# Pre-LN attention and MoE on eight cores: x brought in turned form by its own transfer, key scaling moved behind the rotation

### What is the reference?

```python
def _L0_attn_ref(x, Wqa, Wqb, Wkva, Wkvb, Wout, bout):      # B 4, S 512, E 128, H 16, KVH 4, D 8
    q = (x @ Wqa @ Wqb).reshape(b, s, H, D)
    kv = (x @ Wkva @ Wkvb).reshape(b, s, KVH, D, 2)
    k, v = (kv[..., 0], kv[..., 1])
    q, k = _rope(q), _rope(k)
    scores = jnp.einsum('bqhd,bkhd->bhqk', q, repeat(k)) * scale     # causal
    w = jax.nn.softmax(scores, axis=-1)
    return jnp.einsum('bhqk,bkhd->bqhd', w, repeat(v)).reshape(b, s, E) @ Wout + bout

x = x + _L0_attn_ref(_layernorm(x, axis=-1), ...)
x = x + _L0_ffn_ref(_layernorm(x, axis=-1), ...)            # top 2 of 8 experts, each with LoRA
```

### What was edited?

x comes to each core a second time, with features on partitions (x_turned, 256 KB), as the first transfer of the same queue that brings x. x_t is written by that transfer; the transposes, their fillers and ScalarE's copies are gone, and keep_warm at the start does nine products instead of eight. Keys are rotated with the unscaled tables, and their sum is multiplied by rstd afterwards. Queries are handled as before.

```diff
@@ -96,7 +96,7 @@
     return slice(blocks[0], blocks[-1] + 1, step), len(blocks)
 
 
-def bass_preln_attention_moe(nc, x, w_a, w_big, rows, tables, y):
+def bass_preln_attention_moe(nc, x, x_turned, w_a, w_big, rows, tables, y):
     with ExitStack() as ctx:
         def sb(name, shape, dt=F32):
             return ctx.enter_context(nc.sbuf_tensor(name, shape, dt))
@@ -144,11 +144,12 @@
         ve1 = sb("ve1", [P, KT])
         rstd1 = sb("rstd1", [P, KT])
         x_t = sb("x_t", [P, S])
-        rope_k = sb("rope_k", [P, KT, 1, 2 * D])
+        rope_k = tab[:, TAB_K:TAB_Q].rearrange("p (t o c) -> p t o c", t=KT, o=1)
         rope_q = sb("rope_q", [P, KT, 1, 2 * D])
         rot_ka, rot_kb = sb("rot_ka", [P, KT, G, D]), sb("rot_kb", [P, KT, G, D])
         rot_qa, rot_qb = sb("rot_qa", [P, 2, KT, HG, D]), sb("rot_qb", [P, 2, KT, HG, D])
         rk = sb("rk", [P, KT * G, D])
+        rk_plain = sb("rk_plain", [P, KT, G * D])
         rq = sb("rq", [P, QT * H, D])
         rest_k = sb("rest_k", [P, KT * G, D])
         rest_q = sb("rest_q", [P, QT * H, D])
@@ -255,9 +256,10 @@
         wa_summed, wkv_full, wq_full, wkv_done, wq_done = (sem(n) for n in ("wa_summed", "wkv_full", "wq_full", "wkv_done", "wq_done"))
         const_full, const_done = sem("const_full"), sem("const_done")
         bn1_done, stats1, eps1_done, rstd1_done = sem("bn1_done"), sem("stats1"), sem("eps1_done"), sem("rstd1_done")
-        xt_full, xt_done = sem("xt_full"), sem("xt_done")
+        xt_in = sem("xt_in")
         kv_full, q_full = sem("kv_full"), sem("q_full")
         rope_scaled, rot_k, rot_q, rk_done, rq_done = (sem(n) for n in ("rope_scaled", "rot_k", "rot_q", "rk_done", "rq_done"))
+        rk_turned = sem("rk_turned")
         k_high, rest_k_done, k_mid, k_low, k_repeated = (sem(n) for n in ("k_high", "rest_k_done", "k_mid", "k_low", "k_repeated"))
         q_high, rest_q_done, q_mid, q_low = (sem(n) for n in ("q_high", "rest_q_done", "q_mid", "q_low"))
         q_repeated = [sem("q_repeated0"), sem("q_repeated1")]
@@ -289,6 +291,7 @@
         @block.sync
         def _(sp):
 
+            sp.dma_start(x_t[:, :], x_turned).then_inc(xt_in, 16)
             sp.dma_start(x_sb[:, 0:2, :], x[:, 0:2, :]).then_inc(x_in[0], 16)
             sp.dma_start(x_sb[:, 2:KT, :], x[:, 2:KT, :]).then_inc(x_in[1], 16)
             sp.wait_ge(tab_in, 16)
@@ -341,7 +344,7 @@
 
             nc.gpsimd.tensor_scalar(centre_ext[:, 0:E], ident_f[:, :], -1.0 / E, None, ALU.add).then_inc(centre_done, 1)
             nc.gpsimd.memset(centre_ext[:, E:E + 1], 1.0 / E).then_inc(centre_done, 1)
-            pool.wait_ge(xt_done, 2)
+            pool.wait_ge(xt_in, 16)
             pool.wait_ge(tab_in, 16)
             nc.gpsimd.tensor_scalar(xb_t[:, :, :, :], x_t[:, :].rearrange("p (t c q) -> p t c q", t=QT, q=HALF)[:, :, 0:4:3, :],
                                     tab[:, TAB_BOUT:TAB_COLS], None, ALU.add).then_inc(centre_done, 1)
@@ -411,10 +414,6 @@
 
             act.wait_ge(wa_in, 16)
             nc.scalar.activation(wa_scaled[:, :], wa[:, 0:P], ACT.Copy, scale=-1.0 / E, accum_out=wa_less[:, :]).then_inc(wa_summed, 1)
-            for half in range(2):
-                act.wait_ge(xt_full, half + 1)
-                nc.scalar.activation(x_t[:, 2 * half * P:2 * (half + 1) * P], bank(half)[:, 0:2 * P], ACT.Copy).then_inc(xt_done, 1)
-
             act.wait_ge(wkv_full, 1)
             nc.scalar.activation(wqkv[:, P:P + 2 * G * D], bank(6)[:, 0:2 * G * D], ACT.Copy).then_inc(wkv_done, 1)
             act.wait_ge(wq_full, 1)
@@ -589,10 +588,6 @@
             last.then_inc(parts_padded, 1)
 
 
-            dve.wait_ge(rstd1_done, 1)
-            nc.vector.tensor_tensor(rope_k[:, :, 0, :], tab[:, TAB_K:TAB_Q].rearrange("p (t c) -> p t c", t=KT),
-                                    rstd1[:, :].rearrange("p (t o) -> p t o", o=1).to_broadcast([P, KT, 2 * D]), ALU.mult)\
-              .then_inc(rope_scaled, 1)
             def scale_query_table():
                 dve.wait_ge(rep_full, 1)
                 nc.vector.tensor_tensor(rope_q[:, :, 0, :].rearrange("p (t e) c -> p t e c", e=2),
@@ -668,17 +663,21 @@
                 dve.wait_ge(k_full, 1)
                 nc.vector.tensor_copy(k_t[:, 0, keys], bank(K_BANK).bitcast(BF16)[:, keys]).then_inc(k_copied, 1)
 
-            dve.wait_ge(rope_scaled, 1)
             dve.wait_ge(kv_full, 1)
             by_cos(k_src, rope_k, rot_ka[:, :, :, :])
             by_sin(k_src, rope_k, rot_kb[:, :, :, :], 0)
             by_sin(k_src, rope_k, rot_kb[:, :, :, :], 1).then_inc(rot_k, 1)
             dve.wait_ge(rot_k, 1)
-            nc.vector.tensor_tensor(rk[:, :, :], rot_ka[:, :, :, :].rearrange("p t h d -> p (t h) d"),
-                                    rot_kb[:, :, :, :].rearrange("p t h d -> p (t h) d"), ALU.add).then_inc(rk_done, 1)
+            nc.vector.tensor_tensor(rk_plain[:, :, :], rot_ka[:, :, :, :].rearrange("p t h d -> p t (h d)"),
+                                    rot_kb[:, :, :, :].rearrange("p t h d -> p t (h d)"), ALU.add).then_inc(rk_turned, 1)
+            dve.wait_ge(rk_turned, 1)
+            dve.wait_ge(rstd1_done, 1)
+            nc.vector.tensor_tensor(rk[:, :, :].rearrange("p (t h) d -> p t (h d)", t=KT), rk_plain[:, :, :],
+                                    rstd1[:, :].rearrange("p (t o) -> p t o", o=1).to_broadcast([P, KT, G * D]), ALU.mult)\
+              .then_inc(rk_done, 1)
             scale_query_table()
             key_high()
-            dve.wait_ge(rope_scaled, 2)
+            dve.wait_ge(rope_scaled, 1)
             dve.wait_ge(q_full, 1)
             by_cos(q_src[0], rope_q, rot_qa[:, 0, :, :, :])
             key_rest()
@@ -1069,14 +1068,9 @@
                     nc.tensor.matmul(bank(warm_bank)[:, 0:cols], nc.const_aps.tensor(1.0, [P, P], BF16),
                                      nc.const_aps.tensor(1.0, [P, cols], BF16), start=True, stop=True)
 
-            keep_warm(8, HEAD_WARM)
+            keep_warm(9, HEAD_WARM)
             pe.wait_ge(ident_done, 1)
-            for half in range(2):
-                pe.wait_ge(x_in[half], 16)
-                for i in range(2):
-                    last = nc.tensor.transpose(bank(half)[:, i * P:(i + 1) * P], x_sb[:, 2 * half + i, :], ident_f[:, :])
-                last.then_inc(xt_full, 1)
-                keep_warm(1, HEAD_WARM)
+
             def join_weights(rows_of, cols, out, ready):
 
                 nc.tensor.matmul(out[:, 0:cols], wa[rows_of, 0:P], wa[rows_of, P:P + cols], start=True, stop=False)
@@ -1086,7 +1080,7 @@
             pe.wait_ge(wa_summed, 1)
             join_weights(slice(QL, QL + KVL), 2 * G * D, bank(6), wkv_full)
             keep_warm(1, HEAD_WARM)
-            pe.wait_ge(xt_done, 2)
+            pe.wait_ge(xt_in, 16)
             pe.wait_ge(wkv_done, 1)
             for t in range(KT):
                 last = nc.tensor.matmul(kv_ps[:, t, :], x_t[:, t * P:(t + 1) * P], wqkv[:, P:P + 2 * G * D], start=True, stop=True)
@@ -1290,11 +1284,12 @@
         key_of.append(key)
         query_of.append(query)
 
-    in_maps = [{**shared, "x": np.ascontiguousarray(x[core // 2][key_of[core % 2]]), "tables": tables[core % 2]}
-               for core in range(CORES)]
+    xs = [np.ascontiguousarray(x[core // 2][key_of[core % 2]]) for core in range(CORES)]
+    in_maps = [{**shared, "x": xs[core], "x_turned": np.ascontiguousarray(xs[core].transpose(2, 1, 0).reshape(E, S)),
+                "tables": tables[core % 2]} for core in range(CORES)]
     nc = bacc.Bacc("TRN2", target_bir_lowering=False, num_devices=CORES)
     args = [nc.dram_tensor(k, in_maps[0][k].shape, F32, kind="ExternalInput").ap()
-            for k in ("x", "w_a", "w_big", "rows", "tables")]
+            for k in ("x", "x_turned", "w_a", "w_big", "rows", "tables")]
     y = nc.dram_tensor("y", (P, QT, E), F32, kind="ExternalOutput").ap()
     bass_preln_attention_moe(nc, *args, y)
     results = run_bass_kernel_spmd(nc, in_maps, core_ids=list(range(CORES))).results
```

### What did one profiled run look like?

The page is one execution under the profiler, slowest core; times in us unless marked ns, Lnnn a source line. Parts: engine busy times, 40 slices in busy tenths (PEclk is TensorE's granted clock), DMA queues, the critical chain, the costliest instruction groups (busy, mean ns, idle before and its releaser), DMA issues.

```text
span 48.5 us, 1517 instructions; the slowest of 8 cores (47.2 to 48.5 us)
## 1 busy us (share of the span) xinstructions
PE 43.0 (89%) x592; PEld 28.9 (60%) x594; DVE 29.7 (61%) x102; ACT 26.2 (54%) x61; POOL 16.6 (34%) x65
## 2 busy tenths in 40 slices
PE   3999999987998968899999999999799699999900
PEld 1336369753525735466785867985646468889700
DVE  2207620869829999898979744404095896559130
ACT  0913510325299544997978997952356724940000
POOL 3989898000182567045442632400014000000000
DMA  0381154940000000000000000000000000000012
GB/s 0 65 281 46 27 65 140 384 179 24 0 0 0 0 7 14 0 7 0 14 0 0 0 14 0 0 20 0 0 0 0 0 0 0 0 14 0 0 33 75
DMA packets 1128, 1.71 MB, mean 35 GB/s; under 512 B 128, under 2 KB 992, under 8 KB 1120
## 3 DMA queue, kind: packets, MB, share of 16 engines
q1 hardware_dynamic: 720, 1.32, 8.9%
q10 hardware_dynamic: 400, 0.28, 1.9%
HBM read 1.47 MB, written 0.13 MB: 33 GB/s over the span
## 4 chain that ended last, share of the span: by engine, by line
PE 80%; ACT 8%; DVE 3%; issue 3%; DVEq 1%
PE ps L1069 17%; PE ps L1041 11%; PE ps L1217 7%; PE ps L919 5%; PE ps L1007 5%; PE ps L984 5%; PE ps L1209 4%; PE ps L1224 3%; PE ps L1062 2%; PE ps L1092 2%; PE ps L1082 2%; ACT probs L486 2%; PE ps L1077 2%; ACT q_max_t L464 2%; PE ps L945 1%
## 5 line engine op out<-in xcount | busy, mean ns | idle before, releaser
L705 DVE TENSOR_REDUCE neg_max<-ps 128x2 f32<-128x512 f32 (+3 forms) x16 | 12.2, 818 | 1.8 <-PE ps L991 1.8
L1069 PE MATMUL ps<-const-bfloat16-1.0 128*128 128x512 bf16 x30 | 10.7, 463 | 1.0 <-PEq L1295 0.8
L486 ACT ACTIVATE probs<-ps 128x1024 f32<-128x1024 f32 (+1 forms) x12 | 10.3, 885 | 0.7 <-PE ps L1015 0.6
L1041 PE MATMUL ps<-probs,v_aug 128*32 128x64 f32 (+2 forms) x256 | 5.9, 235 | 0.0
L1069 PEld LDWEIGHTS ps<-const-bfloat16-1.0 128*128 128x128 bf16 x32 | 3.4, 114 | 3.5 <-issue 2.4
L1041 PEld LDWEIGHTS ps<-probs,v_aug 128*32 128x32 f32 x256 | 4.7, 109 | 1.0 <-issue 0.3
L984 PE MATMUL ps<-k_t,q_t 64*128 64x256 bf16 (+3 forms) x32 | 4.2, 301 | 0.3 <-ACT probs L486 0.2
L919 PE MATMUL ps<-ident_b,q_parts 128*128 128x128 bf16 x32 | 3.8, 222 | 0.6 <-ACT q_t L456 0.4
L1007 PE MATMUL ps<-q_max_t,k_t 64*128 64x128 bf16 (+1 forms) x72 | 4.0, 224 | 0.0
L1217 PE MATMUL ps<-u_t,wbig 128*128 128x256 f32 x16 | 3.8, 381 | 0.0
L919 PEld LDWEIGHTS ps<-ident_b,q_parts 128*128 128x128 bf16 x32 | 2.1, 97 | 2.7 <-ACT q_t L456 0.9
(11 more groups left out here) (153 smaller groups left out, 79.1 us busy)
## 6 DMA issues: line engine op xcount, KB each, us to landing
wbig<-w_big SPq DMA_DIRECT2D x1, 902.0 KB, 7.0
x_sb<-x SPq DMA_DIRECT2D x2, 128.0 KB, 3.2
tab<-tables ACTq DMA_DIRECT2D x1, 112.5 KB, 3.3
wa<-w_a ACTq DMA_DIRECT2D x1, 96.0 KB, 3.3
row_sb<-rows SPq DMA_DIRECT2D x1, 68.0 KB, 5.1
y<-y_sb SPq DMA_DIRECT2D x1, 64.0 KB, 1.6
y<-y_sb ACTq DMA_DIRECT2D x1, 64.0 KB, 1.6
```

What stands on the lines that cost most here:

```text
L486: nc.scalar.activation(probs[:, g, :, UNIT_PLACES[u], :], score_banks(("exp", g, u))[:, :, 0:n].rearrange("p i (s c) -> p i s c", c=P), AC ...
L705: last = nc.vector.tensor_reduce(neg_max[:, g, block, :], score_banks(("max", g, u))[:, :, at:at + (block + 1) * P], AX.X, ALU.max, negate ...
L1041: last = nc.tensor.matmul(pv_ps[32 * h:32 * h + 32, :].rearrange("p (t q) -> p t q", q=HALF) [:, first:last_block + 1:step, :], v_aug[:, j ...
L1069: nc.tensor.matmul(bank(warm_bank)[:, 0:cols], nc.const_aps.tensor(1.0, [P, P], BF16), nc.const_aps.tensor(1.0, [P, cols], BF16), start=Tr ...
```

### What were the times without the change?

| what | value |
|---|---|
| time, median of 3 runs | 51.39 us (50.3 to 51.46) |
| the profiled execution's own time | 50.3 us |
| its span on the slowest core (8 cores: 47.2 to 48.5) | 48.5 us |
| granted TensorE clock, all cores | 1.000 |
| TensorE matmul busy | 43.0 us, 89% |
| VectorE busy | 29.7 us, 61% |
| ScalarE busy | 26.2 us, 54% |
| GpSimd busy | 16.6 us, 34% |
| share of TensorE in the chain that ended last | 80% |
| DMA | 1.71 MB, mean 35 GB/s |

### What was expected?

A nearly unbroken TensorE chain was taken to set the end: 1.71 us removed, 0.43 added, 1.28 gained at the joined weights, some 0.3 lost to half speed, leaving 1.0 us; likeliest 50.4 us, range 49.9 to 51.3.

### Faster or slower?

New time over old: 1.049, so slower.

The changed kernel is slower: 53.15 us median (52.58 to 54.52, 12 runs) against 50.91 us (50.3 to 51.46, 12 runs), a ratio of 1.049 with a 95% interval of 1.0443 to 1.0538. In the seven executions of 52.58 to 53.26 us the slowest core's span was 50.7 to 51.5, against at most 48.5 in the profiled kernel before.

What follows compares the result with a forecast made beforehand.

Steps and rivals of the forecast that it cites:

- the work removed was on the chain: Head of the TensorE chain, 4.33 to 6.04 us: two pairs of transposes and their fillers removed, 1.71 us; ninth filler adds 0.43.
- 1.0 us of it reaches the end: Of 1.28 us gained at the joined weights, some 0.3 is lost at half speed; rotated queries move from 10.11 to about 9.1.
- the step to full speed: TensorE was taken to run at half speed until about 6.7 us, before and after the change alike.
- the key scaling added on VectorE hides: Before the rotated queries: scaling rotated keys adds about 0.29 us, hidden in VectorE's 0.55 us of idling.
- nothing forbids an earlier start: Head: TensorE isn't waiting for data, x's first half is there at 3.85 us, so joined weights can start at about 4.76.
- the deviation was to end near 7.4 us: Statistics at the head: rstd ends near 7.4 us instead of 6.48, before TensorE asks for it near 7.9.
- The 0.9 us for the extra bytes: Transfer ahead of the statistics' x: 256 KB more cost about 0.9 us at 281 GB/s, the busiest early slice's rate.
- unlikely slow end: Transfers add 2.2 us at 115 GB/s, the deviation holds back query products, the speed step is late: about 52.2 us; slower, 0.07.
- to come at the same time: TensorE's step from half to full speed stays at about 6.7 us, so part of the key-value products runs slow, some 0.3 us.

### Why was the prediction wrong?

**Measured cause.** The change made the chip 4.9% slower, because at its head TensorE was left idle for 0.6 to 1.9 us on seven of eight cores and then ran at half speed. The pair of kernels that tells it has the same transfers (both load only a quarter of x for the statistics): with a wait put before the joined weights it took 55.24 us, with three more products of constants at the start in place of the wait 51.31. With the transfers of the changed kernel itself and three more such products ("fillers") at the start, it took 51.21 us beside 50.46 for the kernel before, a ratio of 1.003 where the change alone has 1.049.

**Right:** the work removed was on the chain, and the joined weights began 1.28 us earlier (4.69 instead of 5.97 us) on the one core that had no gap. **Open:** that 1.0 us of it reaches the end. On that core the products of the output constant began at 14.49 us instead of 15.63, but the cores of the kernel before had them anywhere from 14.28 to 15.63, median 15.07. One reason is that the step to full speed, put at 6.7 us, was that of the slowest core: on another the first eight fillers took 3.21 us instead of 3.57, so full speed had come before 4 us there. The forecast also started from 51.39 us, a median of three; over twelve executions the kernel before took 50.91.

**Right:** the key scaling added on VectorE hides. Alone in the kernel before it gave 50.96 us beside 51.23, and the stretch from the joined weights to the output constant stayed at 9.5 to 9.8 us.

**Wrong, the step that failed:** "nothing forbids an earlier start". It looked at x, there at 3.85 us; but the joined weights are made from w_a, which the sum doesn't name. In the kernel before ScalarE had w_a at 4.04 us on that core:

```profile
4.04 0.31 ACT L413 ACTIVATE wa_scaled<-wa 96x128 f32<-96x128 f32 x1 [1.38 <-DMA wa<-w_a]
```

From there to the joined weights it is 0.54 us in the kernel after, so a start at 4.76 had about 0.2 us to spare (an estimate from these two). And the extra 256 KB were priced as a cost to the statistics' x alone, which shares their queue. The transfers of the other queue were late as well: w_a took 4.5 us to land on the slowest core instead of 3.3, and ScalarE had it at 3.9 to 5.3 us. Four cores had it 0.7 to 1.4 us later than before and stood idle 0.6 to 1.1 us for it. The removed transposes and fillers had reached to 6.04 us and covered all of that.

**Wrong, a size:** the deviation was to end near 7.4 us and ended at 7.1 to 8.9, on five of eight cores 2.0 to 2.6 us later than before, and on three of them TensorE stood idle 0.9 to 1.9 us for it, even where w_a was in time. The 0.9 us for the extra bytes came from one busy slice's rate. The 2.2 us that the prediction worked out from the mean of the first slices, and kept for its unlikely slow end, is what came about.

**Wrong, the price of a wait:** that slow end asked for a late deviation and a late step to full speed together, gave them a chance of 0.07 and came to 52.2 us. Otherwise the speed step was "to come at the same time". But a wait at the head brought the slow speed with it: on five cores the clock fell to 0.50 for 3 to 7 us, on two it had not risen until about 13.5 and 16.3 us, as their fillers of 0.43 us show. An idle microsecond doesn't cost one: on the slowest core the work from the joined weights to the output constant took 13.54 us instead of 9.59, without any further transfer awaited, and in the pair above 1.05 us of lateness came with 3.0 us of half speed. The fixed number of fillers makes it worse: six of them took 2.67 us at half speed, and real work queued behind them.

The Trainium skill says in "TensorE: Matmul & The Clock Gate", section "What's actually happening", that the slow clock is the default and activity releases it. The runs agree in this: fillers took 0.43 us at the start and 0.22 later, and 0.43 for some 10 us more on the core that stood idle for 1.07 us from 4.76 on.

What stays open: why single cores lost the clock although TensorE was busy (last section), so an idle stretch is shown to be enough at this size, not to be needed.

### What carries over to other kernels?

Work that looks removable at the head may be what bridges the arrival of the first data; before it is cut, compare the end of what is left with the landing of the latest input, on every core and with the new transfers added, those of the other queues too. If a gap opens, fill it: three products of constants turned a ratio of 1.049 into 1.003. That repairs the loss and gives no gain, as the fillers take the place of the removed work; whether the new transfer, issued behind the others, would let both go wasn't tried. Time lost to waiting at the head is to be counted with the half speed that it brings, here about 3 us behind a stretch of 1.4 to 2.1.

### What did the runs show of the hardware?

- One 256 KB transfer put first on one queue delayed the 96 KB on the other: 3.1 to 4.5 us to landing on the eight cores instead of 2.7 to 3.4. It also scattered the cores: ScalarE had w_a within 0.7 us of each other before (3.44 to 4.13), within 1.4 after (3.88 to 5.29), within 0.9 in the kernel with twelve fillers (4.10 to 4.96).
- A mean granted clock of 1.000 doesn't say that a core ran at full speed. The slowest core of the kernel after had 1.000, and its fillers took 0.43 us until about 16.3.
- The clock also fell with TensorE busy. Core 1 of the kernel with twelve fillers, windows as above:

```profile
4.00:9.05 5.05, 4.97 (x28) 2.88 (x26) 2.65 (x17) 0.90 (x4) 3.24 (x9) 1.00 0.44 88
9.05:10.20 1.15, 1.15 (x18) 0.97 (x18) 0.70 (x4) 0.42 (x1) 1.01 (x2) 0.56 0.92 337
10.20:11.50 1.30, 1.30 (x4) 0.45 (x3) 1.30 (x8) 0.31 (x1) 0.00 (x0) 0.50 0.49 205
```

  TensorE was busy 4.97 of 5.05 us, much of it with short products, and was at 1.2 GHz until about 12.6 us; this core took 49.5 us where the six cores of that kernel at a mean clock of 1.000 took 47.5 to 48.6. The kernel before has it too: in 6 of 14 executions one of its cores had a mean clock of 0.965 or 0.966 and a span of 49.4 to 49.6 us. Conversely, one core of the kernel before with the extra transfer idled 0.61 us and kept its clock (span 48.3). What decides in such cases wasn't tried.
